# Wo loaded in four spaced quarters, and a final FFN with H blocks between Y tiles

**Profiler page.** One profiled execution on the slowest core, in us unless ns is written; L12 is line 12 of the kernel. 1 busy time (PEld: TensorE's weight loads), 2 busy tenths in 40 slices (PEclk: granted clock), 3 DMA queues, 4 the chain that ended last, 5 costly groups with the idle time before them and its releaser, 6 DMA issues.

```text
span 2120.8 us, 72634 instructions; the slowest of 8 cores (2111.1 to 2120.8 us)
## 1 busy us (share of the span) xinstructions
PE 1960.5 (92%) x26600; PEld 1089.4 (51%) x26600; DVE 1125.5 (53%) x2128; ACT 1354.7 (64%) x1755; POOL 1208.7 (57%) x1300
## 2 busy tenths in 40 slices
PE   6999999999999999979998999997999999999786
PEld 3455555544545555544545555554454555555342
DVE  5544444459544454437854444443975444445384
ACT  2377777756357777775526777776543777777460
POOL 0467777636076777744427777673534677777161
PEclk9999999999999999999999999999999999999895
DMA  9110000368402121157721221217850212211704
GB/s 231 51 23 13 13 13 13 87 144 235 124 22 62 53 74 59 43 149 226 224 71 33 67 66 52 72 42 200 246 178 26 61 52 62 62 52 58 223 1 169
DMA packets 52734, 193.58 MB, mean 91 GB/s; under 512 B 6446, under 2 KB 6574, under 8 KB 52146
## 3 DMA queue, kind: packets, MB, share of 16 engines
q1 hardware_dynamic: 42482, 153.27, 20.4%
q0 software_dynamic: 9920, 35.68, 10.4%
HBM read 163.75 MB, written 58.72 MB: 105 GB/s over the span
## 4 chain that ended last, share of the span: by engine, by line
PE 73%; DVE 11%; issue 6%; DMA 4%; ACT 3%; POOL 2%; DVEq 1%; ACTq 0%; POOLq 0%; SPq 0%
PE ps L457 26%; PE ps L507 19%; PE ps L443 12%; PE ps L408 10%; ACT PT L775 3%; DVE xu L854 2%; PE ps L420 2%; DVE st6b L860 2%; DMA xr<-x_d 2%; DVE st6b L861 2%; PE ps L386 1%; PE ps L600 1%; DMA wvb<-wv 1%; DMA xu<-x 1%; DVE rb L836 1%
## 5 line engine op out<-in xcount | busy, mean ns | idle before, releaser
L775 ACT ACTIVATE PT<-ps 128x1024 bf16<-128x1024 f32 (+3 forms) x1280 | 1094.0, 895 | 335.8 <-PE ps L443 313.0
L457 PE MATMUL ps<-PT,ones_b 64*64 64x512 bf16 (+3 forms) x5120 | 715.5, 353 | 32.7 <-DVE rb L836 25.4
L457 PE MATMUL ps<-PT,vsb 64*64 64x512 bf16 (+3 forms) x5120 | 715.0, 353 | 14.1 <-DVE rb L836 4.2
L507 PE MATMUL ps<-uT,wqkb 64*64 64x512 bf16 x7168 | 478.9, 378 | 6.5 <-DVE t1b L827 5.6
L1064 POOL TENSOR_TENSOR qks<-qks,ropeB_s 128x512 f32<-128x512 f32 x256 | 329.1, 1286 | 207.2 <-DVE t1b L827 207.2
L457 PEld LDWEIGHTS ps<-PT,ones_b 64*64 64x64 bf16 x5120 | 318.1, 104 | 157.5 <-issue 104.4
L457 PEld LDWEIGHTS ps<-PT,vsb 64*64 64x64 bf16 x5120 | 317.7, 104 | 137.3 <-issue 82.3
L1080 POOL TENSOR_SCALAR_AFFINE_SELECT PT<-PT 128x256 bf16<-128x256 bf16 x512 | 205.1, 409 | 218.9 <-ACT PT L775 216.7
L835 DVE COPY nrm<-ps 128x512 f32<-128x512 f32 x128 | 88.5, 692 | 441.0 <-PE ps L457 424.8
L507 PEld LDWEIGHTS ps<-uT,wqkb 64*64 64x64 bf16 x7168 | 231.1, 106 | 139.4 <-issue 46.7
L443 PE MATMUL ps<-qk1q,qk1k 64*64 64x512 bf16 (+3 forms) x2560 | 245.7, 356 | 27.8 <-ACT PT L775 23.3
(11 more groups left out here) (104 smaller groups left out, 1890.8 us busy)
## 6 DMA issues: line engine op xcount, KB each, us to landing
xa<-x SPq DMA_DIRECT2D x64, 512.0 KB, 5.5
xr<-x_d SPq DMA_DIRECT2D x48, 512.0 KB, 3.2
out<-xr SPq DMA_DIRECT2D x48, 512.0 KB, 2.8
xu<-x SPq DMA_DIRECT2D x44, 512.0 KB, 20.0
x_d<-xu SPq DMA_DIRECT2D x36, 512.0 KB, 10.7
wqkb<-wqk POOLq DMA_DIRECT2D x32, 512.0 KB, 5.7
wvb<-wv POOLq DMA_DIRECT2D x16, 512.0 KB, 14.5
wob<-wo POOLq DMA_DIRECT2D x16, 512.0 KB, 16.3
```

Of the source, the lines that this page charges most:

```text
L457: ins = e.matmul(bank(4 + total)[64 * h:64 * h + 64, sg:512], ones_b[r, :] if total else vsb[r, v:v + 64], PT[I % NPT][r, 512 * h + sg:512 ...
L507: ins = e.matmul(bank(6 + w)[m:m + 64, :], wqk[P % 2][rr, col:col + 64], uT[rr, c * S + qb * 512:c * S + qb * 512 + 512], start=(x == 0), ...
L775: e.activation(dst, src, AF.Exp, bias=-CSHIFT, scale=0.125).then_inc(s_exp, 1)
```

**Old kernel.**

| what | value |
|---|---|
| median time of 3 runs (lowest to highest) | 2122.6 us (2122.22 to 2123.25) |
| time of the profiled execution; its span on the slowest core | 2122.58 us; 2120.8 us |
| spans of the 8 cores | 2111.1 to 2120.8 us |
| busy share of PE, DVE, ACT, POOL | 92%, 53%, 64%, 57% |
| granted clock of TensorE, mean | 0.980 |
| chain that ended last: PE, DVE, issue, DMA | 73%, 11%, 6%, 4% (of it `xr<-x_d` 2%) |
| first attention: Wo loads issued, first Wo product | 415.4 us, 448.4 us |
| last attention: Wo loads issued, first Wo product | 1956.2 us, 1998.5 us |
| window 1960 to 1964 us: granted clock, DMA share, GB/s | 1.00, 1.03, 169 |
| window 1968 to 1972 us: granted clock, DMA share, GB/s | 0.50, 1.06, 209 |
| window 2089.4 to 2095.7 us: granted clock, DMA share | 0.98, 0.00 |
| window 2100 to 2105 us: granted clock, DMA share, GB/s | 0.50, 1.04, 377 |
| gathers of W_down and of W_up rows, last batch: issued at | 2078.13 us, 2079.43 us |
| addition of 1024 columns in the residual stage (L854), duration | 1.23 us |
| landing of `xr<-x_d`, shortest, median, longest of 48 | 2.6, 3.2, 26.0 us |
| landing of `wob<-wo`, shortest, median, longest of 16 | 7.6, 16.3, 22.4 us |

**Reference program.**

```python
x = x + attn(layernorm(x), W_qkv, W_o)      # x: 32 x 2048 x 1024, 16 heads of 64, RoPE, causal softmax
z = layernorm(x)
z_bn = batchnorm(mean(z, axis=1))           # one vector per batch
probs = softmax(z_bn @ Wr + br)             # 8 experts
idx, gate = argmax(probs), max(probs)
h = relu(z @ W_down[idx] + b_down[idx])     # 1024 -> 64
y = (h @ W_up[idx] + b_up[idx]) * gate      # 64 -> 1024
x = x + y
```

**Patch.** Wo's four quarter loads, issued together at iteration 287 before, are issued at iterations 287, 293, 299 and 305 of every attention. The other edits act on the last batch, except the gather, whose two loads get a counter each, so that the bias product and the scaling of W_down no longer wait for the W_up rows. In the last batch the additions of tiles 14 and 15 into `acc` go from GpSimd to VectorE, the column sums use bank 6 and come ahead of the last transpose, H has four banks of its own, Y starts after two of the four H blocks, the third and fourth H blocks follow Y tiles 3 and 7, and each Y tile is added in one instruction of 1024 columns instead of two of 512.

```diff
@@ -372,6 +373,9 @@
             return s_ss[t - 12], 16 * (s + 1)
         return (s_su[t - 8], 16 * (2 * s + 2)) if t < 12 else (s_sr[t - 14], 16 * (9 * s + 1))
 
+
+    def sum_bank(q):
+        return 4 if q < BC - 1 else 6
 
     def y_loaded(q, t):
         return s_xr[t % 2], 16 * (9 * q + 2 + t // 2)
...
@@ -563,9 +567,10 @@
         def route_sum(q):
             e.wait_ge(s_c, 16 * NCONST)
             e.wait_ge(s_acc, (q + 1) * NT)
-            e.wait_ge(s_zT, (q + 1) * NT)
+            if q < BC - 1:
+                e.wait_ge(s_zT, (q + 1) * NT)
             for c in range(DC):
-                ins = e.matmul(bank(4)[:, c:c + 1], acc[:, c * 128:(c + 1) * 128],
+                ins = e.matmul(bank(sum_bank(q))[:, c:c + 1], acc[:, c * 128:(c + 1) * 128],
                                ones[:, 0:1], start=True, stop=True, skip_group_check=True)
             ins.then_inc(s_rt, 1)
 
...
@@ -583,12 +588,34 @@
                      start=True, stop=True).then_inc(s_rt, 1)
 
         def route_bias(q):
-            e.wait_ge(s_gat, 32 * (q + 1))
+            e.wait_ge(s_gat, 16 * (q + 1))
             for c in range(DC):
                 ins = e.matmul(bank(5)[0:HE, 0:1], wdg[:, c * HE:(c + 1) * HE],
                                cols[:, DC + c:DC + c + 1],
                                start=(c == 0), stop=(c == DC - 1))
             ins.then_inc(s_rt, 1)
+
+        def h_last(tb):
+            if tb == 0:
+                e.wait_ge(s_rtd, RT_DVE * BC)
+                e.wait_ge(s_x1, BC * NT)
+                e.wait_ge(s_zT, BC * NT)
+            for c in range(DC):
+                ins = e.matmul(bank(tb)[0:HE, :], wdsel[:, c * HE:(c + 1) * HE],
+                               aT[:, c * S + tb * 512:c * S + tb * 512 + 512],
+                               start=(c == 0), stop=(c == DC - 1))
+            ins.then_inc(s_h, 1)
+
+        def y_last(t):
+            q, b = BC - 1, 4 + 2 * (t % 2)
+            e.wait_ge(s_hev, q * NQB + t // 4 + 1)
+            e.wait_ge(s_sel, 2 * BC)
+            if t >= 2:
+                e.wait_ge(s_yev, 2 * q * NT + 2 * (t - 1))
+            for nb in range(2):
+                e.matmul(bank(b + nb), hT[0:97, t * 128:(t + 1) * 128],
+                         wupsel[0:97, nb * 512:(nb + 1) * 512],
+                         start=True, stop=True).then_inc(s_y, 1)
 
         def hmm(q, tb):
             g = q * NQB + tb
...
@@ -601,15 +628,6 @@
                                aT[:, c * S + tb * 512:c * S + tb * 512 + 512],
                                start=(c == 0), stop=(c == DC - 1))
             ins.then_inc(s_h, 1)
-
-        def ymm(q, x, b):
-            t, nb = x // 2, x % 2
-            if x == 0:
-                e.wait_ge(s_hev, (q + 1) * NQB)
-                e.wait_ge(s_sel, 2 * (q + 1))
-            e.matmul(bank(b), hT[0:97, t * 128:(t + 1) * 128],
-                     wupsel[0:97, nb * 512:(nb + 1) * 512],
-                     start=True, stop=True).then_inc(s_y, 1)
 
         e.wait_ge(s_id, 16)
         tr(0)
...
@@ -669,18 +687,20 @@
                 if s + 1 < BC and t == NT - 2:
                     tr((s + 1) * NT)
         q = BC - 1
-        for t in range(13, NT):
-            ztr(q * NT + t)
+        ztr(q * NT + 13)
+        ztr(q * NT + 14)
         route_sum(q)
+        ztr(q * NT + 15)
+        e.wait_ge(s_zT, (q + 1) * NT)
         route_logits(q)
         route_spread(q)
         route_bias(q)
-        for tb in range(NQB):
-            hmm(q, tb)
-        for x in range(2 * NT):
-            if x >= 4:
-                e.wait_ge(s_yev, 32 * q + x - 3)
-            ymm(q, x, 4 + x % 4)
+        h_last(0)
+        h_last(1)
+        for t in range(NT):
+            y_last(t)
+            if t in (3, 7):
+                h_last(t // 4 + 2)
 
     def scalar_program(e):
         e.preload_act_table_set("natural_log_exp_and_others")
...
@@ -730,7 +750,8 @@
             e.wait_ge(s_h, g + 1)
             if tb == 0:
                 e.wait_ge(s_rtd, RT_DVE * (q + 1))
-            e.activation(hT[0:HE, tb * 512:(tb + 1) * 512], bank(4 + tb % 2)[0:HE, :],
+            b = 4 + tb % 2 if q < BC - 1 else tb
+            e.activation(hT[0:HE, tb * 512:(tb + 1) * 512], bank(b)[0:HE, :],
                          AF.Relu, bias=bdsel[:, 0:1]).then_inc(s_hev, 1)
 
         def bn_scale():
...
@@ -914,10 +935,11 @@
                                    ALU.mult, ALU.add).then_inc(s_rtd, 1)
 
         def select_down(q):
-            e.wait_ge(s_gat, 32 * (q + 1))
+            e.wait_ge(s_gat, 16 * (q + 1))
             e.tensor_mul(wdsel[:, :].rearrange("p (c h) -> p c h", h=HE),
                          wdg[:, :].rearrange("p (c h) -> p c h", h=HE),
                          cols[:, 0:DC].unsqueeze(2).to_broadcast([128, DC, HE]))
+            e.wait_ge(s_gau, 16 * (q + 1))
             e.tensor_scalar(wug[0:65, 0:D], wug[0:65, 0:D], gi[0:65, 0:1], None,
                             ALU.mult).then_inc(s_rtd, 1)
             e.wait_ge(s_rt, RT_PE * q + 4)
...
@@ -942,6 +964,17 @@
             else:
                 to = x_tile(q, t)
             e.tensor_add(to[:, h], bank(b), to[:, h]).then_inc(s_yev, 1)
+
+        def yadd_last(t):
+            to = x_tile(BC - 1, t)
+            e.wait_ge(s_y, 2 * (BC - 1) * NT + 2 * t + 2)
+            e.tensor_add(to[:, :], bank(4 + 2 * (t % 2), 2), to[:, :]).then_inc(s_yev, 2)
+
+        def accumulate_last(t):
+            n = (BC - 1) * NT + t
+            e.wait_ge(s_t, n + 1)
+            e.wait_ge(s_acc, n)
+            e.tensor_add(acc[:, :], acc[:, :], t32[n % 2][:, :]).then_inc(s_acc, 1)
 
         def bn_affine():
             e.wait_ge(s_c, 16 * NCONST)
...
@@ -1036,23 +1069,24 @@
                         stats1(n1 + 3)
             norm2(s, NT - 1)
         q = BC - 1
+        accumulate_last(14)
+        accumulate_last(15)
         route_mean(q)
         route_softmax(q)
         route_pick(q)
         route_rows(q)
         select_down(q)
         select_up(q)
-        for x in range(2 * NT):
-            yadd(q, x, 4 + x % 4)
+        for t in range(NT):
+            yadd_last(t)
 
     def gpsimd_program(e):
         def load_wqk(P):
             e.dma_start(out=wqk[P % 2][:, :], in_=wqk_d[P % NPAIR]).then_inc(s_wqk[P % 2], 16)
 
-        def load_wo():
-            for c in range(4):
-                e.dma_start(out=wo[:, c * 2048:(c + 1) * 2048],
-                            in_=wo_d[:, c * 2048:(c + 1) * 2048]).then_inc(s_wo, 16)
+        def load_wo(c):
+            e.dma_start(out=wo[:, c * 2048:(c + 1) * 2048],
+                        in_=wo_d[:, c * 2048:(c + 1) * 2048]).then_inc(s_wo, 16)
 
         def load_wv(c):
             e.dma_start(out=wv[:, c * 2048:(c + 1) * 2048],
...
@@ -1104,7 +1138,7 @@
                                  ).then_inc(s_gat, 16)
             e.indirect_dma_start(out=wug[:, :], out_offset=None, in_=wut_d[:, :],
                                  in_offset=bass.IndirectOffsetOnAxis(ap=rid[1][0:65, 0:1], axis=0)
-                                 ).then_inc(s_gat, 16)
+                                 ).then_inc(s_gau, 16)
 
         def clear_hidden(q):
             e.wait_ge(s_acc, (q + 1) * NT)
...
@@ -1160,11 +1194,14 @@
                 if it == LAST_P + 7:
                     e.wait_ge(s_qk, (s + 1) * NTIL)
                     e.wait_ge(s_rope, (s + 1) * NTIL)
-                    load_wo()
+                    load_wo(0)
+                for c in range(1, 4):
+                    if it == min(LAST_P + 7 + 6 * c, NIT):
+                        load_wo(c)
                 for i, at_it in REST_AT.items():
                     if at_it + 4 == it:
                         normalise(group(s, i))
-            for t in range(NT):
+            for t in range(NT if s + 1 < BC else NT - 2):
                 accumulate(s, t)
                 if s + 1 < BC and t == 1:
                     e.wait_ge(s_s, (s + 1) * NS)
```

More of the change, by code:

```diff
@@ L330, in build_program @@
     s_su = [sem(f"xu_st{i}") for i in range(8)]
+    s_gau = sem("gather_up_ld")
     s_fin, s_ga, s_gb = (sem(n) for n in ("last_st", "bn_scale", "bn_affine"))
@@ L880, in route_mean @@
             e.wait_ge(s_gb, 5)
-            e.scalar_tensor_tensor(zbn[:, :], bank(4)[:, 0:DC], 1.0 / S, gA[:, :],
+            e.scalar_tensor_tensor(zbn[:, :], bank(sum_bank(q))[:, 0:DC], 1.0 / S, gA[:, :],
                                    ALU.mult, ALU.mult).then_inc(s_rtd, 1)
```

**Effect.** New time over old: 0.9952, so close to no change.

The changed kernel takes 2112.5 us (median of 2111.83 and 2113.19) against 2122.9 us before (2122.6 in the table above was the median of three of its four runs): ratio 0.9952, 95% interval 0.9935 to 0.9968, so faster by 10.4 us. The prediction was 2097 us, range 2088 to 2109. The spans of the 8 cores went from 2111.1 to 2120.8 us down to 2100.3 to 2111.7 us, a mean of 2115.4 against 2105.8 us.

The account below looks back on a forecast made before the run. The prediction took TensorE and ScalarE through attention as the bound, with a VectorE wait stopping both at the end of three attentions. It summed 2122.6 - 22 (attention) - 4 (final stage) = 2096.6 us: predicted 2097, range 2088 to 2109.

Parts of the forecast that it names:

- Where the stall is and what it costs: End of second, third and fourth attention: one VectorE wait for the last x1 tile stops TensorE and ScalarE, 29.5 us altogether.
- That one quarter, not four, would compete: End of attention: after the change one Wo quarter, not four, competes with the load of the last x1 tile.
- That the tile beside one quarter lands in 3 to 5 us: Last x1 tile's load at the end of attention: lands in 3 to 5 us, so 6 to 8.5 of 9 us return.
- The term of 22 us for attention: Ends of the last three attentions: the shorter stall gives back 3 x 7.3 = 22 us.
- That the last quarter lands in time: Last Wo quarter in attention: goes out 18 iterations later, about 16 us, leaving some 17 us for landing.
- The rival, that the x loads delay the tile: x loads, not Wo, delay the tile, the stall stays, last quarter lands 5 us late: about 2138 us; chance of slower 0.03.
- The final stage: Final FFN of the last batch: earlier H and Y, less what the later H blocks cost, give net 4 us.
- H begins 2.1 us earlier: Final FFN: the split gather wait and the accumulations give 2 us.
- the additions 6.23 us earlier: Final FFN: Y after two H blocks starts some 4 us earlier; split gather wait and accumulations give 2 us.
- the two H blocks between the Y tiles: Final FFN: later H blocks each stop additions 0.5 us at full clock, nearly 3 at half; 2 us given back.
- The wide additions: Final FFN: cost about the same, 1.23 us for one in the residual stage against two at 0.60 us.

**Why the prediction was wrong.**

The prediction was 2097 us: 22 us from the end of attention, because a single Wo quarter would then compete with the load of the last x1 tile, which would land in 3 to 5 us, and 4 us from the final stage. The time was 2112.5 us. The step that failed is the landing beside one quarter, and with it the term of 22 us, which came to 5.7 us.

The main cause of the 10.4 us is shown by three runs. With the four Wo loads put back together the kernel took 2118.8 us, so the edits of the final stage and the gather give 4.7 us; the spacing of Wo gives 5.7 us, by cutting VectorE's three waits for the last x1 tile from 26.5 us with the loads put back (25.9 in the kernel before) to 19.7 us (means of 8 cores). With all of Wo held back until that tile was added the waits were 8.3 us and the time about 2104 us; with the x loads held back instead they were 19.6 us and the time 2112.9 us. So the Wo loads make most of the stall, and the change took only a quarter of it away. These runs moved the Wo loads of all 8 cores at once. That a core's own loads hold its tile up is read from its queues, where Wo had 82% of the DMA engines' time in that stretch; what those of the other cores add was not separated.

- **Where the stall is and what it costs: right.** A VectorE wait for the last `xr` tile stops TensorE and ScalarE once in each of the last three attentions; TensorE's wait behind it in the last attention fell from 7.1 to 3.9 us on the slowest cores. Between the kernel before and the one with Wo and x held back the waits fell by 19.9 us (25.9 to 6.0) and the first Wo product of the last attention came 15.8 us earlier (1991.9 to 1976.2, means of 8 cores). That is the most that any run gave back there, and it is less than 22.
- **That one quarter, not four, would compete: wrong.** Three quarters went out at 1953.27, 1956.54 and 1959.37 us, and the tile, asked for at 1956.20, was added at 1964.73. The prediction's own figures already said so for the second one: it gave 18 iterations 16 us, so that the second quarter leaves 5.3 us after the first, and in its rows the tile is asked for 3.9 us after the first Wo load, hence 1.4 us ahead of the second quarter and under way with it for the rest of 3 to 5 us. The iterations were no shorter than it took them: TensorE's six after iteration 287 last 6.15 us. But GpSimd sent the first quarter 2.9 us late and the third 2.8 us early. Making GpSimd wait for TensorE's iterations changed nothing (2112.8 us).
- **That the tile beside one quarter lands in 3 to 5 us: wrong, and the larger miss.** With really one quarter out it took 7.1 us on the slowest core and, from issue to addition, 7.2 us as a mean and no less than 6.1 us on any core; the waits were 16.0 us, and the time 2109.0 us. The 3 to 5 us are what the tile takes with no Wo load beside it (4.9 us from issue to addition as a mean, 5.7 us to land on the slowest core). The prediction names no row for them. In the kernel before (slowest core) the median landing of the 48 such loads is 3.2 us, but the three beside Wo took 10.6 to 11.9 us and the other 45 no more than 6.9 us. The shortest and longest of the table of the kernel before, 2.6 and 26.0 us, are those of all transfers of the `xr` buffers; for these loads they are 3.0 and 11.9 us.
- **The term of 22 us for attention** was therefore 5.7 us. In all experiments the time never came under 2103 us: holding Wo back gives the stall's time back but makes TensorE wait for Wo, 4.7 us in sum.
- **That the last quarter lands in time: right.** It went out 18.9 us after the first, where 16 were expected, and TensorE never waited for Wo in the changed kernel.
- **The rival, that the x loads delay the tile: wrong.** Held back alone they changed nothing (waits 19.6 against 19.7 us).
- **The final stage: right, 4 us predicted, 4.7 measured (3.2 to 7.9).** As means of 8 cores and against the last Wo product, H begins 2.1 us earlier (2 predicted), the additions 6.23 us earlier (6 predicted) and the end comes 4.46 us earlier, so that the two H blocks between the Y tiles gave back 1.8 us where 2 were expected. On the slowest cores they stop the additions for 0.96 and 2.60 us, and 3.0 us came back at the end there. The wide additions take 1.22 us, as two half ones did. The second block runs at a granted clock of 0.53, near the lower of the two levels (1.2 against 2.4 GHz), after a stretch in which TensorE was busy 2.11 of 3.70 us. The accumulations moved to VectorE start the column sums 2.3 us earlier, but the router's product then waits until ScalarE has emptied the last transpose, and begins only 0.9 us earlier; the rest of H's gain lies between that product and H, where the wait for the gather was split.

Two queues that both have work share the engines, and Wo's has the larger part: 82% of the engines' time against 19% before, 54% against 37% with a single quarter. The Trainium skill, DMA: Bandwidth & Descriptors, Queues, rings and completion order, says that a DMA engine goes round its queues a whole packet at a time. The traces agree that a tile asked for later is served beside Wo and not behind it: in the kernel before it was added at 1970.82 with 0.66 MB of Wo still to come. They show as well that being served beside it is slow: 10.6 us to land.

**What to carry to other kernels.**

A short load on the critical path has to be judged by what else its DMA engines are doing in those few microseconds: the queue shares of exactly that stretch say it, a median landing time over the run doesn't. Spreading a bulk load over time helps in full only if its first piece is clear of the short load, since one piece of 0.5 MB already cost 7.7 of the 18.2 us of waits that four cost. An interval counted in loop iterations is kept only if the engine that issues is in step at both of its ends: here six iterations lasted 6.15 us on TensorE, and the issues were 3.3 us apart.

**What the runs showed of the hardware.**

A Wo quarter is dear for its size. In the stretch with one quarter the software queue moved 0.52 MB in 53.6% of 7.3 us, about 7.5 us per MB; the hardware queue in the run without Wo moved 1.08 MB in 61.0% of 5.8 us, 3.3 us per MB. Read in this way for the stretch of the last tile's load in the other traces with Wo beside it, the two are 5.9 to 7.1 and 2.7 to 3.2 us per MB; within one stretch Wo takes 2.0 to 2.5 times as long per MB. Wo's loads also convert f32 to bf16, so that they read twice what is counted; whether that is the whole of the factor was not tried.

The cores stall in pairs. In each of (0,1), (2,3), (4,5) and (6,7) one core waits longer than the other, in the kernel before by 5.2 to 6.2 us, after by 3.6 to 8.1 us, and in the kernel with the four loads put back by 0.7 to 5.3 us. Which of the two it is changes from run to run: in two runs of the same kernel before, core 0 was 6.0 us longer than core 1, and then 3.7 us shorter. In the profiled run after the change the spans of a pair differ by 6.9 to 11.4 us. As the time is that of the slowest core, the longer one counts. The Trainium skill, HBM Reference, Specifications (TRN2), says that the two cores of a pair share one HBM domain's bandwidth. No run here shows it, as none stopped one of the two, so the cause of the pairing stays open. So does what of the 3.76 us, which a tile alone in its core's queues still cost, is owed to other cores.
